# A two-layer graph network with experts on one core: the gate matrix becomes the loaded weight, and the routing pass is put in another order

## The chip, the cores and the metric

The kernel runs on one core of one Trainium2 chip. The metric is the device time of one launch in microseconds (us). The core has five engines that run side by side and meet at semaphores: TensorE (PE; its weight loads are shown as PEld), VectorE (DVE), ScalarE (ACT), GpSimd (POOL) and SyncE (SP, which here only starts transfers).

## What is computed

The input is x (4096 rows of 128) and an adjacency matrix (4096 x 4096). Four layers follow one another, each added to x: an attention over the graph, a recurrence of 30 steps, a second attention, and a mixture of eight experts. The change touches the last:

```python
H = gelu(xf @ W1 + b1)                       # xf: normalised rows, 128 features; H: 512
probs = softmax(H @ Wg + bg)                 # 8 experts
assign = argmax(probs)
y = H @ Wd[e] + bd[e]                        # e = assign
out = probs[e] * y
```

## The kernel before

The program is a row of stages, each a block in which all engines start together and end together: `normalise_a`, `prepare_weights`, the first attention, `recurrence`, `normalise_b` with two short ones, the second attention, then `choose_experts` (L1355) and `run_experts` (L1644). Rows are handled in 8 chunks of 512 rows, each of 4 tiles of 128.

`choose_experts` computes H for every chunk, finds each row's expert and its probability (the gate), and writes each row into a table in memory that is sorted by expert. PE's order for chunk c (loop at the end of its block, L1435): turn the normalised rows of chunk c+2 (L1394, 4 transposes), the hidden layer of chunk c+1 (L1404 to L1406: 4 blocks of 128 features, each three fp16 products of 512 columns), the logits of chunk c (L1414: 16 fp32 products, 4 tiles by 4 blocks, with a 128x128 piece of H as the loaded weight and 8 columns of the gate matrix moving past it), and the ranks of chunk c-1 (L1426, L1428: 14 small bf16 products that count how many earlier rows chose the same expert). ACT copies the turned rows to fp16 (L1453), applies the gelu to the four blocks (L1460) and the exponential to 32 logits a row group (L1467). DVE normalises rows (L176), takes the rest that the fp16 copy leaves (L1495), chooses (L1500 to L1516), finds the places (L1522 to L1530), sums the exponentials and writes the gate into the row (L1535 to L1540). In the first six chunks it also splits the experts' bias row into three bf16 parts, one step a chunk (L1547 to L1561). After the last chunk DVE computes the table of tiles (L1568 to L1596), and only then the last chunk's gate. POOL copies x beside the rows (L1623), one chunk after each chunk sent, and sends each chunk with four indirect transfers (L1630). Its last instruction waits until all of them have landed; 40 products without a use (L1445) stand at the end of PE's block.

The order is written out by hand, and each engine works through its own list in order. So an instruction that waits holds up everything behind it on its engine.

`run_experts` then loads 40 tiles of the sorted table in 10 groups of 4 (L1671), computes H again, and multiplies each tile by its own expert's matrix (L1707 to L1709, 12 products a tile). The bias is added by one product ahead of these, ones times the bias row: L1703, bf16, whose three used rows hold the three parts. The rows are scattered to the output by POOL (L1806).

`prepare_weights` (L727 on) scales weights, and a number of its DVE instructions run one after another from L745 to L804. Here the change adds instructions. In `recurrence`, SP issues eight long transfers that fill the sorted table with blank rows.

## Time and profile before

| | us |
|---|---|
| median of 3 runs | 1491.76 (1489.18 to 1499.67) |
| the profiled execution, its own time | 1487.03 |
| its span, first to last instruction | 1485.2 |
| mean granted TensorE clock | 0.953 |
| PE, DVE, ACT, POOL busy | 1322.9, 1276.3, 1117.0, 790.5 |

The profile is of one execution. A share of busy time says nothing on which engine holds a stage; that is read from the stage itself. `choose_experts` begins at 1296.0 us of the span, its last transfer is issued at 1377.9, and the tiles that `run_experts` loads first are asked for from 1382.5; its first product on PE starts at 1387.6.

### The profile page before, as it was taken

How to read it: one execution, taken by the hardware profiler on the slowest of the kernel's cores; microseconds unless marked ns; L12 is line 12 of the kernel's file. 1: busy time of each engine (PE TensorE's matmuls, PEld its weight loads, DVE VectorE, ACT ScalarE, POOL GpSimd, SP SyncE). 2: the span in 40 equal slices, each digit the busy share in tenths (PEclk: the TensorE clock that was granted, in tenths of full speed). 3: DMA queues.
4: the chain of work that ended last, by engine and by line, in shares of the span. 5: the costliest groups of instructions: out<-in, count | busy, mean ns of one | idle time of the engine just before them, and what ended most of it. 6: DMA issues, size and time to landing. Idle time of an engine off the chain costs nothing. (4 is left out here: it accounts for less than half of the span.)

```text
span 1485.2 us, 28525 instructions
## 1 busy us (share of the span) xinstructions
PE 1322.9 (89%) x7995; PEld 844.6 (57%) x7995; DVE 1276.3 (86%) x2255; ACT 1117.0 (75%) x1784; POOL 790.5 (53%) x1035
## 2 busy tenths in 40 slices
PE   5599999999968999999999966899999999699596
PEld 4344444444426888888888865344444444277374
DVE  6789999999979999999999975789999999756263
ACT  6477777777738999999999945787878878474473
POOL 4144554454537999999999963123332333226154
PEclk9799999999988999999999988999999999887898
DMA  6045555545519960000000020455555555002330
GB/s 253 1 170 198 187 185 195 186 181 198 198 47 335 335 206 0 0 0 0 0 0 0 0 114 1 144 196 199 197 177 193 196 198 198 1 26 77 95 100 23
DMA packets 64680, 185.95 MB, mean 125 GB/s; under 512 B 4190, under 2 KB 46434, under 8 KB 48116
## 3 DMA queue, kind: packets, MB, share of 16 engines
q1 hardware_dynamic: 61236, 178.40, 35.0%
q0 software_dynamic: 2816, 6.37, 1.2%
q10 hardware_dynamic: 576, 0.53, 0.1%
q8 instruction: 27, 0.44, 0.1%
q14 instruction: 25, 0.20, 0.0%
HBM read 144.71 MB, written 41.09 MB: 125 GB/s over the span
## 5 line engine op out<-in xcount | busy, mean ns | idle before, releaser
L907 PEld LDWEIGHTS r_p_y<-w_ffn,r_z_t 128*128 128x128 f32 x1920 | 255.1, 194 | 6.3
L907 PE MATMUL r_p_y<-w_ffn,r_z_t 128*128 128x128 f32 x1920 | 254.9, 276 | 0.0
L1017 POOL TENSOR_TENSOR r_stat<-r_stat,minus_half 128x4 f32<-128x4 f32 x240 | 242.1, 1009 | 18.8
L554 POOL TENSOR_TENSOR b_lo<-b_prob,b_hi 128x1024 f16<-128x1024 f32 x32 | 79.9, 2498 | 257.7 <-ACT b_hi L525 257.7
L598 DVE SCALAR_TENSOR_TENSOR b_prob<-b_adj,b_prob 128x1024 f32<-128x1024 int32 x128 | 188.2, 1474 | 25.1 <-ACT b_prob L518 24.8
L598 DVE SCALAR_TENSOR_TENSOR a_prob<-a_adj,a_prob 128x1024 f32<-128x1024 int32 x128 | 182.2, 1423 | 19.1 <-ACT a_prob L518 19.0
L518 ACT ACTIVATE b_prob<-b_p_s,shift,g_unit 128x1024 f32<-128x1024 f32 x128 | 154.1, 1204 | 52.9 <-PE b_p_s L454 52.7
L518 ACT ACTIVATE a_prob<-a_p_s 128x1024 f32<-128x1024 f32 x128 | 131.0, 1023 | 72.6 <-PE a_p_s L454 72.6
L976 DVE BATCH_NORM_STATS2 r_parts<-r_z 128x6 f32<-128x256 f32 x480 | 181.9, 421 | 1.3 <-ACT r_z L931 1.3
L554 POOL TENSOR_TENSOR a_lo<-a_prob,a_hi 128x1024 f16<-128x1024 f32 x32 | 81.6, 2549 | 180.7 <-ACT a_hi L525 180.7
L969 DVE SCALAR_TENSOR_TENSOR r_h<-r_tanh,r_p_y 128x512 f32<-128x512 f32 x240 | 164.3, 684 | 4.8 <-ACT r_tanh L927 2.2
L927 ACT ACTIVATE r_tanh<-r_p_y 128x512 f32<-128x512 f32 x240 | 143.6, 598 | 18.4 <-PE r_p_y L885 17.5
L525 ACT CAST a_hi<-a_prob 128x1024 f16<-128x1024 f32 x128 | 133.0, 1039 | 27.6 <-DVE a_prob L598 26.2
L931 ACT ACTIVATE r_z<-r_h 128x512 f32<-128x512 f32 x240 | 150.2, 626 | 3.1 <-DVE r_h L969 3.1
L896 PE MATMUL r_p_t<-early,r_z_unit 128*128 128x128 f32 x960 | 145.3, 275 | 0.0
L944 ACT COPY r_z_t<-r_p_t 128x512 f32<-128x512 f32 x240 | 138.1, 576 | 7.5 <-PE r_p_t L896 7.5
L525 ACT CAST b_hi<-b_prob 128x1024 f16<-128x1024 f32 x128 | 132.6, 1036 | 14.7 <-DVE b_prob L598 14.1
L606 DVE TENSOR_TENSOR a_lo<-a_prob,a_hi 128x1024 f16<-128x1024 f32 x96 | 128.2, 1335 | 0.0
L982 DVE TENSOR_TENSOR r_z_unit<-r_z,r_stat 128x256 f32<-128x256 f32 x240 | 114.1, 476 | 4.2 <-POOL r_stat L1017 4.2
L606 DVE TENSOR_TENSOR b_lo<-b_prob,b_hi 128x1024 f16<-128x1024 f32 x96 | 116.6, 1215 | 0.8
L896 PEld LDWEIGHTS r_p_t<-early,r_z_unit 128*128 128x128 f32 x960 | 114.2, 143 | 1.1 <-issue 1.1
L904 PE MATMUL r_p_y<-bias_ffn,ones_bf 128*128 128x512 bf16 x240 | 92.6, 386 | 23.1 <-ACT r_z_t L944 19.6
(297 smaller groups left out, 3048.9 us busy)
## 6 DMA issues: line engine op xcount, KB each, us to landing
a_adj<-in_adj_t SPq DMA_DIRECT2D x64, 1024.0 KB, 4.8
b_adj<-in_adj_t SPq DMA_DIRECT2D x64, 1024.0 KB, 4.8
sorted_rows<-blank SPq DMA_DIRECT2D x7, 4160.0 KB, 32.7
e_got<-sorted_rows SPq DMA_DIRECT2D x36, 130.0 KB, 2.1
sorted_rows<-blank SPq DMA_DIRECT2D x1, 4290.0 KB, 34.5
x_rows<-in_x SPq DMA_DIRECT2D x4, 512.0 KB, 7.1
wd_raw<-in_wd SPq DMA_DIRECT2D x1, 2048.0 KB
late<-in_late SPq DMA_DIRECT2D x1, 756.0 KB
```

The source lines that it names most:

```text
L518: nc.scalar.activation(prob[st][:], p_s[st % 2][:], ACT.Exp, bias=0.0 if is_a else k.shift[:, 0:1], scale=1.0 / UNIT ** 2 if is_a else k.g ...
L525: nc.scalar.copy(hi[st][:], prob[st][:]).then_inc(s["hi_ready"], 1)
L554: nc.gpsimd.tensor_tensor(lo[POOL_STEP][:], prob[POOL_STEP][:], hi[POOL_STEP][:], ALU.subtract).then_inc(s["lo_pool_ready"], 1)
L598: nc.vector.scalar_tensor_tensor(prob[st][:], adj[transfer % ADJ][:, st % 2, :], 0.0, prob[st][:], ALU.is_gt, ALU.mult).then_inc(s["masked ...
L606: nc.vector.tensor_tensor(lo[st][:], prob[st][:], hi[st][:], ALU.subtract).then_inc(s["lo_ready"], 1)
L896: last = nc.tensor.transpose(p_t[g % TB][:, P * t:P * t + P], z_unit[g][:, D * t:D * t + D], k.ident[:])
L907: last = nc.tensor.matmul(out[:, D * t:D * t + D], z_t[g % R][:, P * t:P * t + P], k.w_ffn[:], start=False, stop=(t == TPC - 1), skip_grou ...
L927: nc.scalar.activation(tanh[g % R][:], p_y[g % YB][:], ACT.Tanh).then_inc(s["tanh_ready"], 1)
L931: nc.scalar.activation(z[g][:], h[g % R][:], ACT.Silu).then_inc(s["z_ready"], 1)
L969: nc.vector.scalar_tensor_tensor(h[g % R][:], tanh[g % R][:], 0.01, p_y[g % YB][:], ALU.mult, ALU.add)\
L976: last = nc.vector.bn_stats(parts[g][:, i, :], tiles(z[g])[:, 2 * i:2 * i + 2, :].rearrange("p t d -> p d t"))
L1017: nc.gpsimd.tensor_tensor(stat[g][:, 1, :], stat[g][:, 0, :], k.minus_half[:], ALU.pow)\
```

## The change

In `choose_experts` the logits are computed the other way round: for each of the four blocks of H, a 128x32 weight (the block's 8 gate columns and 24 columns of zero) is loaded and the 512 rows of H move past it in fp32. The four results go to partitions 0, 32, 64 and 96 of one tile. ACT copies it to memory, and four fp32 products per chunk, each with a 128x128 piece of that copy as the loaded weight and 8 columns of a matrix of ones and zeros moving, add the four blocks and turn the result back to rows (`logit_rows`). The exponential is replaced: ACT computes t = tanh(x/2), and DVE takes 1/(1-t), their sum S, and 1/(2S-8), since e^x = 2/(1-t) - 1. Rows are turned three chunks ahead instead of two; choosing and ranking come a chunk later; gates are written before the table. POOL copies x for all chunks before it sends any. The bias row stays fp32 and is multiplied by ones in fp32, so the splitting goes. `prepare_weights` builds the two new constants. Semaphores of the first two stages are cleared by SP at the head of the recurrence; ten-odd semaphores on which transfers land, and a small tile, get a place of their own for the whole program.

```diff
...
+WIDE = 32
...
+            nc.vector.memset(k.wg_wide[:], 0.0).then_inc(s["wide"], 1)
+            nc.vector.tensor_reduce(k.fold[:], k.ident.rearrange("p (h e) -> p e h", e=WIDE), AX.X, ALU.add)
+            dve.wait_ge(s["wide"], 1)
+            nc.vector.tensor_copy(k.wg_wide[:, :, 0:E], wg.rearrange("p (h e) -> p h e", e=E))
...
+            for spent in k.spent:
+                sp.sem_clear(spent)
...
+        half, expo = (k.sb("c_" + n, [P, TPC, E], F32, ctx) for n in ("half", "expo"))
...
+        l_t = [k.sb(f"c_l_t{i}", [P, TPC * P], F32, ctx) for i in range(2)]
+        p_lt = k.ps("c_p_lt", [P, TPC * P], ctx)
+        p_small = k.ps("c_p_small", [P, 2 * TPC + 1, E], ctx)
+        p_l, p_rank = p_small[:, 0:TPC, :], p_small[:, TPC:2 * TPC + 1, :]
...
             def logits(c):
+
                 pe.wait_ge(s["gelu_ready"], HC * (c + 1))
+                if c > 0:
+                    pe.wait_ge(s["lt_kept"], c)
+                for h in range(HC):
+                    last = nc.tensor.matmul(p_lt[WIDE * h:WIDE * h + WIDE, :], k.wg_wide[:, h, :], hid[c % 2][:, h, :],
+                                            start=True, stop=True)
+                last.then_inc(s["lt_ready"], 1)
+
+            def logit_rows(c):
+
+                pe.wait_ge(s["lt_kept"], c + 1)
                 if c > 0:
                     pe.wait_ge(s["logits"], c)
                 for t in range(TPC):
-                    for h in range(HC):
-                        last = nc.tensor.matmul(p_l[:, t, :], hid[c % 2][:, h, P * t:P * t + P], k.wg[:, E * h:E * h + E],
-                                                start=(h == 0), stop=(h == HC - 1))
+                    last = nc.tensor.matmul(p_l[:, t, :], l_t[c % 2][:, P * t:P * t + P], k.fold[:, 0:E], start=True, stop=True)
                 last.then_inc(s["l_ready"], 1)
...
-            for c in range(CHUNKS):
-                if c + 2 < CHUNKS:
-                    turn_rows(c + 2)
+            turn_rows(2)
+            for c in range(CHUNKS + 2):
                 if c + 1 < CHUNKS:
                     hidden(c + 1)
-                logits(c)
-                if c > 0:
-                    ranks(c - 1)
-            ranks(CHUNKS - 1)
+                if c < CHUNKS:
+                    logits(c)
+                if c + 3 < CHUNKS:
+                    turn_rows(c + 3)
+                if 0 <= c - 1 < CHUNKS:
+                    logit_rows(c - 1)
+                if 0 <= c - 2 < CHUNKS:
+                    ranks(c - 2)
...
+            def gelu(c, h):
+                act.wait_ge(s["h_ready"], HC * c + h + 1)
+                if c > 1:
+                    act.wait_ge(s["lt_ready"], c - 1)
+                nc.scalar.activation(hid[c % 2][:, h, :], p_h[h][:], ACT.Gelu, bias=k.b1[:, h:h + 1],
+                                     scale=k.e_unit[:, 3:4]).then_inc(s["gelu_ready"], 1)
+
+            def keep(c):
+                act.wait_ge(s["lt_ready"], c + 1)
+                if c > 1:
+                    act.wait_ge(s["l_ready"], c - 1)
+                nc.scalar.copy(l_t[c % 2][:], p_lt[:]).then_inc(s["lt_kept"], 1)
+
+            def half_tanh(c):
+
                 act.wait_ge(s["shifts"], c + 1)
                 if c > 0:
-                    act.wait_ge(s["weighed"], 2 * c - 1)
-                nc.scalar.activation(expo[:], shifted[c % 2][:], ACT.Exp).then_inc(s["exps"], 1)
+                    act.wait_ge(s["weighed"], 5 * c - 4)
+                nc.scalar.activation(half[:], shifted[c % 2][:], ACT.Tanh, scale=0.5).then_inc(s["tanhs"], 1)
 
             front(0)
             front(1)
-            gelus(0)
-            for c in range(CHUNKS):
-                if c + 2 < CHUNKS:
-                    front(c + 2)
-                if c + 1 < CHUNKS:
-                    gelus(c + 1)
-                if c > 0:
-                    exps(c - 1)
-            exps(CHUNKS - 1)
+            for h in range(HC):
+                gelu(0, h)
+            front(2)
+            for c in range(CHUNKS + 2):
+                for h in range(HC):
+                    if c + 1 < CHUNKS:
+                        gelu(c + 1, h)
+                    if h == 1 and 0 <= c - 2 < CHUNKS:
+                        half_tanh(c - 2)
+                if c < CHUNKS:
+                    keep(c)
+                if c + 3 < CHUNKS:
+                    front(c + 3)
 
...
             def choose(c):
 
                 dve.wait_ge(s["l_ready"], c + 1)
-                nc.vector.tensor_tensor(logit[:].rearrange("p t e -> p (t e)"), p_l[:].rearrange("p t e -> p (t e)"),
+                nc.vector.tensor_tensor(logit[:].rearrange("p t e -> p (t e)"), p_l.rearrange("p t e -> p (t e)"),
...
                 dve.wait_ge(s["chosen"], 4 * c + 1)
                 if c > 1:
-                    dve.wait_ge(s["exps"], c - 1)
+                    dve.wait_ge(s["tanhs"], c - 1)
                 nc.vector.tensor_tensor(shifted[c % 2][:], logit[:], wide(red[:, 0, :]), ALU.subtract).then_inc(s["shifts"], 1)
...
             def weigh(c):
 
-                dve.wait_ge(s["exps"], c + 1)
+                dve.wait_ge(s["tanhs"], c + 1)
+                nc.vector.tensor_scalar(chosen[:, 2], half[:], -1.0, 1.0, ALU.mult, ALU.add).then_inc(s["weighed"], 1)
+                dve.wait_ge(s["weighed"], 5 * c + 1)
+                nc.vector.reciprocal(expo[:], chosen[:, 2]).then_inc(s["weighed"], 1)
+                dve.wait_ge(s["weighed"], 5 * c + 2)
                 nc.vector.tensor_reduce(red[:, 2, :], expo[:], AX.X, ALU.add).then_inc(s["weighed"], 1)
-                dve.wait_ge(s["weighed"], 2 * c + 1)
-                nc.vector.reciprocal(red[:, 3, :], red[:, 2, :]).then_inc(s["weighed"], 1)
-                dve.wait_ge(s["weighed"], 2 * c + 2)
+                dve.wait_ge(s["weighed"], 5 * c + 3)
+                nc.vector.tensor_scalar(red[:, 5, :], red[:, 2, :], 2.0, -float(E), ALU.mult, ALU.add).then_inc(s["weighed"], 1)
+                dve.wait_ge(s["weighed"], 5 * c + 4)
+                nc.vector.reciprocal(red[:, 3, :], red[:, 5, :]).then_inc(s["weighed"], 1)
+                dve.wait_ge(s["weighed"], 5 * c + 5)
                 nc.vector.tensor_copy(pack[c][:, :, TAG], k.tags[:, TPC * c:TPC * c + TPC])
                 nc.vector.tensor_scalar(pack[c][:, :, GATE], red[:, 3, :], k.e_back[:, 0:1], None, ALU.mult)\
                     .then_inc(s["to_row"], 1)
-
-            def bias_parts(step):
...
-            for c in range(3):
+            for c in range(4):
                 rows(c)
-            rows_low(0)
-            rows_low(1)
+                if 0 <= c - 1 < 2:
+                    rows_low(c - 1)
             for i in range(CHUNKS):
                 nc.vector.memset(pack[i][:, :, GATE + 1:ROW], 0.0)
-            for c in range(CHUNKS):
-                if c + 2 < CHUNKS:
-                    rows_low(c + 2)
+            rows_low(2)
+            for c in range(CHUNKS + 2):
+                if c + 4 < CHUNKS:
+                    rows(c + 4)
+                if 0 <= c - 2 < CHUNKS:
+                    places(c - 2)
+                if 0 <= c - 1 < CHUNKS:
+                    choose(c - 1)
                 if c + 3 < CHUNKS:
-                    rows(c + 3)
-                choose(c)
-                if c > 0:
-                    places(c - 1)
-                    weigh(c - 1)
-                if c < 6:
-                    bias_parts(c)
-            places(CHUNKS - 1)
+                    rows_low(c + 3)
+                if 0 <= c - 2 < CHUNKS:
+                    weigh(c - 2)
             table()
-            weigh(CHUNKS - 1)
...
-            copy_x(0)
-            copy_x(1)
             for c in range(CHUNKS):
-                if c + 2 < CHUNKS:
-                    copy_x(c + 2)
+                copy_x(c)
+            for c in range(CHUNKS):
                 send(c)
...
                     out, tile = p_y[q % 2][:, t, :], slice(P * t, P * t + P)
-                    nc.tensor.matmul(out, k.ones_bf[:], k.bd_parts[:, own[t]], start=True, stop=False)
+                    nc.tensor.matmul(out, k.ones[:], k.bd[:, own[t]], start=True, stop=False)
                     for h in range(HC):
...
-        k.bd_parts = k.sb("bd_parts", [P, E * D], BF16)
-        k.bd_rest = k.sb("bd_rest", [1, 2, E * D])
-        k.bd_mid = k.sb("bd_mid", [1, E * D], BF16)
...
+        k.wg_wide = k.sb("wg_wide", [P, HC, WIDE])
+        k.fold = k.sb("fold", [P, WIDE])
...
+        k.to_row = [k.sb(f"e_to_row{i}", [P, TPC], I32) for i in range(2)]
+        k.landed = {n: [k.sem(f"{n}{i}", ctx) for i in range(count)]
+                    for n, count in (("a_adj_in", ADJ), ("b_adj_in", ADJ), ("m_adj_in", 1), ("c_sent", 1),
+                                     ("e_got_in", GOT), ("e_stored", 2))}
```

## Rows read from the trace of the kernel before

**Rows 1.** Windows: stretch, length, busy time of each engine, granted clock, DMA

```profile
1320.00:1327.00 7.00, 7.00 (x65) 5.67 (x65) 5.26 (x22) 5.58 (x7) 2.27 (x2) 1.00 0.06 20
1356.50:1366.00 9.50, 7.73 (x62) 7.64 (x60) 4.90 (x28) 0.23 (x1) 5.18 (x6) 0.50 0.20 74
...
1401.26:1473.50 72.24, 69.39 (x644) 51.76 (x644) 41.74 (x89) 49.05 (x78) 36.21 (x36) 0.98 0.23 68
```

**Rows 2.** Timeline of PE, one chunk: start, length, engine, line, operation, count

```profile
1320.34 0.19 PE L1426 MATMUL c_p_rank<-c_one_hot,before_row 128*128 128x8 bf16 x2
...
1320.70 0.64 PE L1394 MATMUL c_p_ft<-early,c_pack 128*128 128x128 f32 x4
1321.17 0.38 PE L1404 MATMUL c_p_h<-c_f_hi,w_hi 128*128 128x512 f16 x1
...
1323.76 3.63 PE L1414 MATMUL c_p_l<-late,c_hid 128*128 128x8 f32 x32
...
1327.25 0.19 PE L1426 MATMUL c_p_rank<-c_one_hot,before_row 128*128 128x8 bf16 x2
```

**Rows 3.** Timeline of POOL: the first chunk's sends, and the last

```profile
1324.41 1.31 POOL L1630 DMA_INDIRECT sorted_rows<-c_pack,c_to_row  x1 [26.71 <-DVE c_pack L1540]
1326.01 0.96 POOL L1630 DMA_INDIRECT sorted_rows<-c_pack,c_to_row  x1 [0.30 <-issue]
...
1376.98 0.96 POOL L1630 DMA_INDIRECT sorted_rows<-c_pack,c_to_row  x1 [0.30 <-issue]
```

**Rows 4.** Timeline: the first and the last logits, and the last gate

```profile
1308.63 3.82 PE L1414 MATMUL c_p_l<-late,c_hid 128*128 128x8 f32 x32
...
1356.59 6.97 PE L1414 MATMUL c_p_l<-late,c_hid 128*128 128x8 f32 x32
...
1372.15 0.23 DVE L1540 TENSOR_SCALAR c_pack<-c_red,e_back 128x4 f32<-128x4 f32 x1
```

**Rows 5.** Timeline of PE: fp32 products of 256 columns at full clock

```profile
33.83 1.99 PE L358 MATMUL a_p_kq<-early,a_f_t 128*128 128x256 f32 x8 [1.74 <-ACT a_f_t L337]
```

**Rows 6.** Timeline of ACT and DVE, one chunk

```profile
1327.43 0.19 DVE L1500 TENSOR_TENSOR c_logit<-c_p_l,late 128x32 f32<-128x32 f32 x1 [1.30 <-PE c_p_l L1414]
...
1328.27 0.58 ACT L1453 CAST c_f_hi<-c_p_ft 128x512 f16<-128x512 f32 x1 [0.68 <-PE c_p_ft L1394]
...
1328.76 0.18 DVE L1522 TENSOR_TENSOR c_place<-c_p_rank,c_taken 128x32 f32<-128x32 f32 x1
1328.88 1.28 ACT L1460 ACT_TABLE_LOAD   x1
...
1330.08 0.17 DVE L1535 TENSOR_REDUCE c_red<-c_expo 128x4 f32<-128x32 f32 x1
1330.17 2.78 ACT L1460 ACTIVATE c_hid<-c_p_h,late,e_unit 128x512 f32<-128x512 f32 x4
...
1331.55 0.69 DVE L1495 TENSOR_TENSOR c_f_lo<-c_p_ft,c_f_hi 128x512 f16<-128x512 f32 x1
...
1332.16 1.11 DVE L176 TENSOR_SCALAR c_pack<-x_rows,x_stats,rstd 128x128 f32<-128x128 f32 x4
...
1334.26 0.23 ACT L1467 ACTIVATE c_expo<-c_shifted 128x32 f32<-128x32 f32 x1
```

**Rows 7.** Timeline of DVE in `prepare_weights`

```profile
62.12 4.41 DVE L750 TENSOR_REDUCE w_own<-wd_raw 128x1 f32<-128x4096 f32 x1
```

**Rows 8.** Waits of SP's queue: who waited for whom, us in total, times, longest

```profile
SPq L851 <- PEq L851: 350.7, 1, 350.7
```

**Rows 9.** Timeline of PE in `run_experts`: a bias product and its neighbours

```profile
1457.35 0.22 PE L1709 MATMUL e_p_y<-wd_hi,e_hid_lo 128*128 x1
1457.41 0.23 PE L1703 MATMUL e_p_y<-bd_parts,ones_bf 128*128 x1
1457.53 0.22 PE L1707 MATMUL e_p_y<-wd_hi,e_hid_hi 128*128 x1
```

**Rows 10.** Groups by line over the whole trace: fp32 products of 128 columns

```profile
L907 PE MATMUL r_p_y<-w_ffn,r_z_t 128*128 128x128 f32 x1920 | 254.9, 276 | 0.0
```

More of the change, by code:

```diff
@@ L62 @@
 NOWHERE = 2.0 * N
+GOT = 5
+WIDE = 32
 BLANKS = 8
@@ L77, in __init__ @@
         self.nc, self.ctx, self.io = nc, ctx, io
+        self.spent = []
     def sb(self, name, shape, dt=F32, ctx=None):
@@ L86, in sem, with many, once @@
         return ctx.enter_context(self.nc.semaphore(name))
+    def many(self, prefix, names, ctx):
+        return {n: self.sem(prefix + n, ctx) for n in names}
+    def once(self, prefix, names, ctx):
+        s = self.many(prefix, names, ctx)
+        self.spent += s.values()
+        return s
 def columns(tensor, widths):
@@ L125, in adjacency @@
     return ([k.sb(f"{tag}adj{i}", [P, 2, 2 * CHUNK], I32, ctx) for i in range(ADJ)],
-            [k.sem(f"{tag}adj_in{i}", ctx) for i in range(ADJ)])
+            k.landed[tag + "adj_in"])
 def prefetch(k, sp, adj, adj_in):
@@ L142, in row_stats @@
     names = ("measured", "inverting")
-    s = {n: k.sem(tag + n, ctx) for n in names}
+    s = (k.once if tag == "ax_" else k.many)(tag, names, ctx)
     s["variance"] = k.sb(tag + "variance", [P, 2, TPC], F32, ctx)
@@ L197, in normalise_a @@
                  "inverted", "unit_ready", "t_ready", "hi_ready", "lo_ready")
-        s = {n: k.sem("a_" + n, ctx) for n in names}
+        s = k.once("a_", names, ctx)
         x_in = [k.sem(f"x_in{i}", ctx) for i in range(X_PARTS)]
@@ L733, in prepare_weights @@
         names = ("scaled", "bias", "qk", "first", "second", "squared", "columns", "rooted", "bounds", "owned",
-                 "all_ready", "e_scale")
-        s = {n: k.sem("w_" + n, ctx) for n in names}
+                 "all_ready", "e_scale", "wide")
+        s = k.once("w_", names, ctx)
         wd = k.wd[:].rearrange("p c e d -> p (c e d)")
@@ L1325, in _ @@
                             dve.wait_ge(s["s_free"], n + 2)
-                            dve.wait_ge(s["adj_in"], 8 * (n + 2 - half))
+                            dve.wait_ge(adj_in, 8 * (n + 2 - half))
                             dve.wait_ge(s["run_step"], 2 * n + c + 1)
@@ L1378, in choose_experts @@
         p_h = [k.ps(f"c_p_h{i}", [P, CHUNK], ctx) for i in range(HC)]
-        p_l = k.ps("c_p_l", [P, TPC, E], ctx)
-        p_rank = k.ps("c_p_rank", [P, TPC + 1, E], ctx)
-        names = ("f_ready", "ft_ready", "ft_hi", "ft_lo", "h_ready", "gelu_ready", "l_ready", "logits", "shifts", "exps",
-                 "choices", "chosen", "placed", "bias_part", "weighed", "x_copied", "rank_ready", "to_row", "taken")
+        l_t = [k.sb(f"c_l_t{i}", [P, TPC * P], F32, ctx) for i in range(2)]
+        p_lt = k.ps("c_p_lt", [P, TPC * P], ctx)
+        p_small = k.ps("c_p_small", [P, 2 * TPC + 1, E], ctx)
+        p_l, p_rank = p_small[:, 0:TPC, :], p_small[:, TPC:2 * TPC + 1, :]
+        names = ("f_ready", "ft_ready", "ft_hi", "ft_lo", "h_ready", "gelu_ready", "lt_ready", "lt_kept", "l_ready", "logits", "shifts", "tanhs",
+                 "choices", "chosen", "placed", "weighed", "x_copied", "rank_ready", "to_row", "taken")
         s = {n: k.sem("c_" + n, ctx) for n in names}
-        sent = k.sem("c_sent", ctx)
+        sent = k.landed["c_sent"][0]
         block = ctx.enter_context(nc.Block())
@@ L1453, in front @@
                 nc.scalar.copy(f_hi[c % 2][:], p_ft[c % 2][:]).then_inc(s["ft_hi"], 1)
-            def gelus(c):
-                for h in range(HC):
-                    act.wait_ge(s["h_ready"], HC * c + h + 1)
-                    if c > 1:
-                        act.wait_ge(s["l_ready"], c - 1)
-                    nc.scalar.activation(hid[c % 2][:, h, :], p_h[h][:], ACT.Gelu, bias=k.b1[:, h:h + 1],
-                                         scale=k.e_unit[:, 3:4]).then_inc(s["gelu_ready"], 1)
-            def exps(c):
+            def gelu(c, h):
[10 more added lines that the diff above has]
+            def half_tanh(c):
                 act.wait_ge(s["shifts"], c + 1)
                 if c > 0:
-                    act.wait_ge(s["weighed"], 2 * c - 1)
-                nc.scalar.activation(expo[:], shifted[c % 2][:], ACT.Exp).then_inc(s["exps"], 1)
+                    act.wait_ge(s["weighed"], 5 * c - 4)
+                nc.scalar.activation(half[:], shifted[c % 2][:], ACT.Tanh, scale=0.5).then_inc(s["tanhs"], 1)
             front(0)
             front(1)
-            gelus(0)
-            for c in range(CHUNKS):
-                if c + 2 < CHUNKS:
-                    front(c + 2)
-                if c + 1 < CHUNKS:
-                    gelus(c + 1)
-                if c > 0:
-                    exps(c - 1)
-            exps(CHUNKS - 1)
+            for h in range(HC):
[11 more added lines that the diff above has]
+                    front(c + 3)
         @block.vector
@@ L1633, in _, with run_experts @@
             pool.wait_ge(k.blanked, 16 * BLANKS)
-            copy_x(0)
-            copy_x(1)
             for c in range(CHUNKS):
-                if c + 2 < CHUNKS:
-                    copy_x(c + 2)
+                copy_x(c)
+            for c in range(CHUNKS):
                 send(c)
             pool.wait_ge(sent, 16 * TPC * CHUNKS)
-def run_experts(k, order, routed):
+def run_experts(k, order, routed, to_row):
     nc = k.nc
-    RING = 5
+    RING = GOT
     with ExitStack() as ctx:
@@ L1652, in run_experts @@
         done = [k.sb(f"e_done{i}", [P, TPC, D], F32, ctx) for i in range(2)]
-        to_row = [k.sb(f"e_to_row{i}", [P, TPC], I32, ctx) for i in range(2)]
         p_ft = [k.ps(f"e_p_ft{i}", [P, TPC * P], ctx) for i in range(2)]
@@ L1658, in run_experts @@
         s = {n: k.sem("e_" + n, ctx) for n in names}
-        got_in = [k.sem(f"e_got_in{i}", ctx) for i in range(RING)]
-        stored = [k.sem(f"e_stored{i}", ctx) for i in range(2)]
+        got_in, stored = k.landed["e_got_in"], k.landed["e_stored"]
         block = ctx.enter_context(nc.Block())
@@ L1820, in experts @@
         choose_experts(k, order, routed)
-        run_experts(k, order, routed)
+        run_experts(k, order, routed, k.to_row)
 def build(nc, io):
```

25 lines of the change are left out of this document (4 added, 21 removed).

## The prediction

> **What bounds the kernel now.** The edits lie in two late stages, so the shares over the span say little; I read stretches of these stages, first in the windows. In 1320 to 1327 PE is busy for all of its 7.00 us at full clock, DVE for 5.26, ACT for 5.58: PE holds the middle of `choose_experts` [rows 1]. PE's timeline gives a chunk in parts: ranks 1320.34 to 1320.70 (0.36), transposes to 1321.17 (0.47), hidden layer to 1323.76 (2.59), logits to 1327.25 (3.49, or 0.109 for each of 32 records, two per fp32 product), 6.91 in all [rows 2]. The logits are the largest part and the one that is replaced.
>
> What ends the stage is not PE. POOL's timeline [rows 3] has the first send at 1324.41 and the last at 1376.98 to 1377.94. One send takes 0.96 and 0.30 of issue, so a chunk of four takes 5.04 and eight take 40.3. That POOL's list spans 53.5 is because it waits for gates. The last gate is written at 1372.15, behind the table, and its sends begin 1.04 later [rows 3, 4]. At the end the clock is low: 1356.5 to 1366 is at 0.50, which is 1.2 of 2.4 GHz [rows 1], and the last 32 logit records take 6.97 instead of 3.63 [rows 2, 4]; PE had been busy up to the fall, but half of it with products of 8 columns.
>
> `run_experts` is PE's as well: 69.39 busy of 72.24 [rows 1].
>
> **The change part by part.**
>
> *The gate products.* Call their time in a chunk L. A record of 256 fp32 columns starts 0.23 after the one before ((1.99 - 0.38) / 7, with 0.38 for the last) [rows 5], so one of 512 takes about 0.445, and four products are eight records. One after another that is 3.56. If the four column groups ran side by side, it would be the two records of one product, 0.89. No row shows a product on a part of the array beside another, so these are the ends. I take 2.2, the middle: it is also what comes out if the two records of one product stay in order and only neighbours of different groups overlap (five record times, 5 x 0.445). Four groups side by side are no gift: each product's own two records lie between it and the next group.
>
> The Trainium skill ("TensorE: Matmul & The Clock Gate", Part 3) says that products on different column groups run concurrently and gives 2.38x for three of them. By it L would be near 0.9 to 1.5. It also says ("TensorEngine Tiling (Array Packing)", Key Properties) that a change of tiling mode drains the engine, which happens twice a chunk here. No row of this case bears on either.
>
> *The rest of PE's chunk.* Added: four fp32 products of 8 columns, eight records of 0.109, 0.87. Transposes, hidden layer and ranks stay. A chunk is 0.47 + 2.59 + 0.87 + 0.36 = 4.29 plus L: 6.5 at L = 2.2, against 6.91.
>
> *The other engines in a chunk* [rows 6]. ACT: gelus 2.78, front copy 0.58, copy of the logits 0.58 (same size), tanh 0.23 in the exponential's place: 4.2, if no table is loaded. Before, two loads of 1.28 came on top; they go only if tanh is served by the gelu's table. No row shows the two together, so ACT lies between 4.2 and 6.7. I take 4.2, and since PE bounds at 6.5 this is worth nothing by itself. DVE: choose 1.33 (1327.43 to 1328.76, seven small instructions of 0.19), places 1.32, the rest of fp16 0.69, rows 1.11, and the gate from 4 to 7 small instructions, 1.4: 5.9. The bias split (about 0.7 a chunk) goes. POOL: 5.04, its copies now ahead. So PE stays the bound down to L = 1.6, DVE from there to below.
>
> A new wait: tanh of chunk c-2 stands between the gelus of chunk c+1 and waits until DVE has begun the gate of chunk c-3, which comes behind choose and the fp16 rest. That is some 3.6 after PE begins the chunk, while ACT is ready at 2.2. Two gelus, the logit copy and the next front copy queue behind it, end about 6.6 after PE's start, and PE needs the third gelu's bank only 1.3 into its next chunk. Hidden, with over 2 us to spare.
>
> *When the stage ends.* The first logits start at 1308.63 [rows 4]; up to there nothing changes but the order of copies and of one transpose. From there PE does L and transposes, then a chunk without ranks (3.93 + L), then a full one: ranks of chunk 0 end at 1308.63 + 0.47 + 3.93 + 4.29 + 3L = 1317.3 + 3L. Places, choose, fp16 rest and gate take DVE 4.7, a send begins 1.0 later: first send at 1323.0 + 3L, which is 1329.6, 5.2 later than now, since gates come two chunks behind. Sends of later chunks come one PE chunk apart. Two more full chunks and two without transposes (3.82 + L) bring PE to 1333.5 + 7L = 1348.9; the gate of chunk 4 is ready 4.0 after that and is sent from 1354. The last chunks need little from PE (no hidden layer), so their gates wait for POOL and not the reverse: four chunks of sends back to back, 20.2, end at 1358.7 + 7L = 1374.1. Before, it was 1377.94. Gain 3.8. The gain has a floor under it: POOL can't end before 1323.0 + 3L + 40.3, which for L = 0.9 is 1366.0, a gain of 11.9. For L = 3.56 the formula gives 1383.6, a loss of 5.7. The table (4.2 of DVE ahead of the last gate) goes off this path, but POOL's list stands in its place, and the low clock at the end is hidden by POOL too.
>
> *Constants in `prepare_weights`.* A fill, a reduction and a copy, about 0.2 each (the small ones above take 0.19), ahead of the 4.41 reduction in DVE's list [rows 7]; DVE is the engine that ends this stage, so 0.6 is paid. From nothing to 1.0.
>
> *Semaphore clears and places.* Some thirty on SP ahead of the blank transfers; SP waits 350.7 at the end of that stage [rows 8], so nothing, and if each took 0.1 the transfers would still have 350 us of cover. POOL's eight early copies may stretch DVE's first rows by a few tenths; 0.
>
> *The fp32 bias product.* Before, from its start to the next product is 0.12 (1457.41 to 1457.53) [rows 9]. Now it is two fp32 records. In the recurrence such records of 128 columns come every 0.133 (254.9 / 1920) [rows 10]; the cheapest fp32 record of any row is 0.109 [rows 2]. So 0.266, with 0.218 as the lower end; the upper, if load and product don't overlap, is twice 0.133 + 0.109, 0.48. 40 products by 0.266 - 0.12 are 5.8 (3.9 to 14). PE bounds these groups, nothing hides it.
>
> **Sum.** -3.8 + 0.6 + 5.8 = +2.6: 1487.03 becomes 1489.6. The profiled execution is 4.7 under the median of the runs, so on the median 1491.76 + 2.6 = 1494.4.
>
> **Rivals.** (1) *Full overlap of the groups*, L = 0.9: stage -11.9, sum -5.5, 1486.3. For it speaks that different columns of the array are used; against it, the paired records. (2) *No overlap*: the eight records stream one after another, PE's chunk is 7.85 and longer than now. It decides from L above 2.7, where the stage stops gaining. Stage +5.7, sum +12.1, 1503.9: slower, though under 1%. For it: every fp32 record seen waits for the one before. (3) *The clock*: it fell in the stage although PE was busy [rows 1]. If products with 32 loaded columns hold it down too, a chunk at 1.2 GHz costs up to 6.5 more (logit records 6.97 for 3.63, [rows 2, 4]); with four of the chunks so, +26 less the 3 that low clock costs now, 1517. Against it: with 512 columns moving, far less of PE's time than before goes to 8-column products. (4) *The tables stay*: ACT at 6.7 a chunk passes PE's 6.5, and the tanh in the middle of the gelus then delays the copies: some 7.2 a chunk, +0.7 for seven, 1499. The skill ("ScalarE: Activation LUTs", Table sets) lists tanh with exp and with sigmoid, and the gelu in a set apart; by that list two loads a chunk would stay.
>
> **How the numbers follow.** The profile can tell about 1% (15 us) from no change. Chances: forecast 0.42, (1) 0.21, (2) 0.19, (3) 0.10, (4) 0.08. The forecast and (1), (2), (4) all lie within 1%; only (3), and (2) with a dear bias product, is slower by more; faster by over 1% would need 15 us where POOL's floor leaves 11.9, less 4.5 at least for bias and constants, and is left for the scatter of the runs (3 runs spread over 10 us). So 0.07 / 0.80 / 0.13. Range: from (1) less that scatter, 1481, to (2) plus it, 1508.
>
> **What would show it.** Starts of the gate products: 3.56, 2.2 or 0.9 for eight records; PE's chunk 6.5; no table load after the first gelu; POOL's first send near 1330 and its last near 1374, without gaps in the last four chunks; groups in `run_experts` 0.6 longer. It is wrong if the stage ends before 1366, if PE's clock stands at 0.5 in the middle chunks, or if the bias products cost nothing.

## The result, and the profile after

The changed kernel takes 1481.09 us (median of 8 runs, 1478.28 to 1483.33), the kernel before 1488.87 us on the same chip (8 runs, 1484.20 to 1499.67). The ratio is 0.9947, with a 95% interval of 0.9925 to 0.9969: a small gain of 7.8 us, where 2.6 us of loss were forecast. The profiled execution took 1482.3 us, its span is 1480.5 us.

PE's timeline of the kernel after, one chunk of `choose_experts` (start, length, engine, line, operation, count), answers [rows 2]:

```profile
1332.90 0.38 PE L1427 MATMUL c_p_h<-c_f_hi,w_lo 128*128 128x512 f16 x1
1333.21 1.06 PE L1435 MATMUL c_p_lt<-c_hid,wg_wide 128*32 128x512 f32 x8
1334.21 0.66 PE L1415 MATMUL c_p_ft<-early,c_pack 128*128 128x128 f32 x4
1334.70 0.96 PE L1445 MATMUL c_p_small<-fold,c_l_t 128*128 128x8 f32 x8
1335.51 0.19 PE L1456 MATMUL c_p_small<-c_one_hot,before_row 128*128 128x8 bf16 x2
```

The eight gate records are through 1.00 us after they begin (1333.21 to 1334.21), where 32 logit records took 3.49. The windows of two chunks, and of the end of the stage (stretch, length, busy time of PE, PEld, DVE, ACT and POOL, granted clock, DMA), answer [rows 1]:

```profile
1324.85:1330.18 5.33, 5.33 (x48) 2.88 (x48) 4.35 (x23) 3.24 (x6) 0.00 (x0) 1.00 0.00 0
1330.18:1335.51 5.33, 5.33 (x48) 2.88 (x48) 4.37 (x22) 3.96 (x8) 3.93 (x4) 1.00 0.21 75
1346.20:1366.00 19.80, 14.56 (x101) 7.93 (x94) 16.06 (x82) 1.16 (x4) 15.16 (x16) 0.74 0.31 108
```

A chunk is 5.33 us, for 6.91 before, and PE is still full in it. POOL's timeline answers [rows 3]:

```profile
1299.83 4.51 POOL L1651 COPY c_pack<-x_rows 128x512 f32<-128x512 f32 x8 [0.50 <-SPq L1377]
1330.67 1.31 POOL L1658 DMA_INDIRECT sorted_rows<-c_pack,c_to_row  x1 [26.33 <-DVE c_pack L188]
1332.28 0.96 POOL L1658 DMA_INDIRECT sorted_rows<-c_pack,c_to_row  x1 [0.30 <-issue]
...
1370.49 0.96 POOL L1658 DMA_INDIRECT sorted_rows<-c_pack,c_to_row  x1 [0.30 <-issue]
```

The 32 sends run from 1330.67 to 1371.45, 40.8 us, in one chain without a gap. I call the time from POOL's first copy to the end of its last send the stage: it was 81.97 us (from 1295.97 to 1377.94) and is 71.62, a difference of 10.35 us between these two executions. The kernel before began the stage with this line:

```profile
1295.97 1.72 POOL L1623 COPY c_pack<-x_rows 128x512 f32<-128x512 f32 x3 [0.50 <-SPq L1358]
```

Not all of the 10.35 us is the change's. In this one execution of the kernel before the clock was down for a while under the last chunk's hidden layer (a granted 0.84 over 1345.00 to 1356.50): products come 0.42 apart that at full clock come 0.21 apart.

```profile
1349.72 0.63 PE L1404 MATMUL c_p_h<-c_f_hi,w_hi 128*128 128x512 f16 x1
1350.14 0.63 PE L1405 MATMUL c_p_h<-c_f_lo,w_hi 128*128 128x512 f16 x1
```

One experiment below (the kernel before with constant columns) has the same code in this stage. Its granted clock was 1.00 over the like stretch (1346.00 to 1357.50), and its stage took 79.04 us, 2.9 less. Its first and last line:

```profile
1296.95 1.73 POOL L1623 COPY c_pack<-x_rows 128x512 f32<-128x512 f32 x3 [0.50 <-SPq L1358]
1375.03 0.96 POOL L1630 DMA_INDIRECT sorted_rows<-c_pack,c_to_row  x1 [0.31 <-issue]
```

The changed kernel's code of this stage took 71.62, 71.01 and 71.29 us in three traces (the profile after, and the runs below with the bias twice and with constant columns and the fp32 bias). So the gain in the stage is 9.2 us in the mean, and 7.4 to 11.0 by the pair that one takes. `run_experts` gives part of it back. From its first transposition to the end of POOL's last issue it took 92.74 us and takes 94.61. Its timeline answers [rows 9]:

```profile
1450.61 0.22 PE L1733 MATMUL e_p_y<-wd_hi,e_hid_lo 128*128 x1
1450.67 0.48 PE L1727 MATMUL e_p_y<-bd_rows,ones 128*128 x2
1450.99 0.22 PE L1731 MATMUL e_p_y<-wd_hi,e_hid_hi 128*128 x1
1451.05 0.22 PE L1732 MATMUL e_p_y<-wd_lo,e_hid_hi 128*128 x1
...
1451.78 0.48 PE L1727 MATMUL e_p_y<-bd_rows,ones 128*128 x2
```

From the bias product to the next one is now 0.32, for 0.12. Yet the tile takes 1.11 us (1450.67 to 1451.78), as before: the twelve products behind the bias have closed up from 0.99 to 0.79. That is the surprise that half of the experiments are about.

Two more steps of the prediction are in ACT's timeline. The first gelu's load is the only one of a table in the stage, and the tanh waits for DVE, then runs between gelus:

```profile
1306.48 1.28 ACT L1492 ACT_TABLE_LOAD   x1
...
1331.38 1.45 ACT L1492 ACTIVATE c_hid<-c_p_h,late,e_unit 128x512 f32<-128x512 f32 x2 [0.46 <-PE c_p_h L1427]
1333.73 0.23 ACT L1506 ACTIVATE c_half<-c_shifted 128x32 f32<-128x32 f32 x1 [0.91 <-DVE c_chosen L1578]
1333.87 1.43 ACT L1492 ACTIVATE c_hid<-c_p_h,late,e_unit 128x512 f32<-128x512 f32 x2
```

The stage began 3.9 us later in this execution than in the one before. In the eleven other executions below, of both kernels' kinds, it began between 1295.33 and 1298.09, so most of the 3.9 is scatter of the stages ahead, which the change hardly touches; this is why stages are compared below by their length.

### The profile page after: what moved, and what is told of

Read it like the earlier page. It is cut to its first block and busy times, and to the rows that moved or that the text cites. A ratio compares the mean times of both kernels' runs of the same rounds, so it can differ in the third digit from the quotient of the medians.

```text
span 1480.5 us, 28347 instructions
## 1 busy us (share of the span) xinstructions
PE 1296.1 (88%) x7847; PEld 824.5 (56%) x7907; DVE 1277.0 (86%) x2275; ACT 1105.5 (75%) x1780; POOL 790.7 (53%) x1035
## 5 line engine op out<-in xcount | busy, mean ns | idle before, releaser
L477 PE MATMUL a_p_o<-a_hi,row_hi 128*128 128x512 f16 x256 | 97.1, 379 | 14.8 <-DVE a_lo L618 14.1
```

## The experiments

Each run has its whole time beside the kernel before on the same chip (1488.8, 1487.0 and 1486.9 us in the three groups of runs), and from its trace the length of the stage, of `run_experts`, or of both, as the question asks. Each is one trace; the old code of the stage differs by 2.9 us between two traces, the new one by 0.6 between three. The code cuts show the lines that matter, not each line of an edit.

**One column group.** All four gate products accumulate in the same 32 columns; the copy and the four products behind it then take these 32 rows only.

```
-  p_lt[WIDE * h:WIDE * h + WIDE, :] ... start=True, stop=True
+  p_lt[0:WIDE, :] ... start=(h == 0), stop=(h == HC - 1)
```

> The changed kernel (1481.1 us) with its four gate products of a chunk accumulating one after the other into the same 32 columns of TensorE instead of side by side in four column groups; nothing else differs, and the output is the same. Theory 'the groups really overlap': the eight records of a chunk, 1.0 us in the changed kernel, take 8 x 0.445 = 3.6 us or a little less; TensorE's chunk grows from 5.33 to 7.9 us and becomes the bound of the stage instead of GpSimd's sends; the first send starts some 3 x 2.6 = 7.7 us later and the sends come in gaps of 7.9 us, so the dispatch stage (from GpSimd's first copy to its last send, 71.6 us) becomes 86 to 89 us and the whole 1495 to 1499 us: the overlap alone is worth more than the whole gain. Rival 'the eight records would be short in any case, as the loaded weight has 32 columns and not 128': they stay under 2 us, the stage stays under 76 us and the whole under 1486 us.

PE's timeline of this run:

```profile
1330.74 3.62 PE L1435 MATMUL c_p_lt<-c_hid,wg_wide 128*32 128x512 f32 x8
1334.29 0.66 PE L1415 MATMUL c_p_ft<-early,c_pack 128*128 128x128 f32 x4
```

Eight records take 3.55 us, so the rival by which a weight of 32 columns is short in any case falls. The stage is 88.83, the whole 1497.59 us, ratio to before 1.0063 (1.0040 to 1.0085): slower than before. Without the overlap, the new way of multiplying out the gates loses time; with it, the changed kernel is some 16 us faster than this run.

**Two column groups.** First and third product in one group, second and fourth in the other.

```
+  p_lt[WIDE * (h % 2):WIDE * (h % 2) + WIDE, :] ... start=(h < 2), stop=(h > 1)
```

> The changed kernel with the four gate products of a chunk in two column groups of TensorE, the first and third in one, the second and fourth in the other. If the time of the eight records goes with the number that share a group (1.0 us for four groups, 3.6 for one), they take 1.8 to 2.0 us, TensorE's chunk 6.2 us and the stage 75 to 78 us (by the prediction's line 1358.7 + 7L for its end: 4 to 5 us over the sends' floor); the whole 1485 to 1488 us. If two groups already overlap as well as four, the stage stays under 73 us; if neighbours issued one after the other in different groups don't overlap unless all four groups are in use, it takes 86 us or more.

```profile
1328.21 1.91 PE L1435 MATMUL c_p_lt<-c_hid,wg_wide 128*32 128x512 f32 x8
1330.05 0.66 PE L1415 MATMUL c_p_ft<-early,c_pack 128*128 128x128 f32 x4
```

1.84 us, a stage of 77.98 and 1487.87 us, ratio 1.0002 (0.9979 to 1.0025). With one, two and four groups the records take 3.55, 1.84 and 1.00: the time goes with the number of records in one group. With four groups what is left is the time of two records, as many as one fp32 product has.

**Half of the sends.** Two of the four sends of a chunk; half of the routed rows are left out.

```
-  for t in range(TPC):
+  for t in range(TPC // 2):
```

> The changed kernel with two of the four GpSimd sends of a chunk; it leaves out the other half of the routed rows. In the changed kernel the 32 sends follow each other without a gap from the first to the last (40.8 us), 5.1 us a chunk against TensorE's 5.33. Theory 'GpSimd's sends set the end of the stage': with 16 sends the last one ends with the other engines' last chunk: VectorE's last weighing, which in the changed kernel is 7.5 us ahead of the last send's end. The stage takes 71.6 - 7.5 + 2.5 = 66 to 67 us. If the other engines set it, the stage stays over 70 us.

The stage fell to 61.85 us, 9.8 less, the one run took 1470.83 us. That the sends end the stage holds; my price didn't. I had counted from DVE's last work at 1363.94, which is the table and not a gate: the sends never wait for it. In this run too DVE's table ends after the last send, at 1360.24 + 0.18 against 1359.58:

```profile
1358.62 0.96 POOL L1658 DMA_INDIRECT sorted_rows<-c_pack,c_to_row  x1 [0.30 <-issue]
```

**The exponential back.** ScalarE's Exp in place of the tanh, and VectorE's two operations in place of five; everything else as changed.

```
-  nc.scalar.activation(half[:], shifted[c % 2][:], ACT.Tanh, scale=0.5)
+  nc.scalar.activation(half[:], shifted[c % 2][:], ACT.Exp)
```

> The changed kernel with the exponential taken from ScalarE's Exp again instead of the tanh, in the new order of work; the five VectorE operations a chunk that make it from a tanh are two again. If the two table loads of a chunk (2.6 us) come back, ScalarE needs 3.7 + 2.6 = 6.3 to 6.7 us a chunk where TensorE needs 5.33, and the stage of 71.6 us gets 6 to 10 us longer, the whole 1487 to 1491 us, nearly all of the gain. If the loads hide in the time in which ScalarE waits anyway (its share is 0.70 of a chunk): 1481 to 1483 us.

ACT's timeline of this run, and the sends that waited:

```profile
1326.81 1.28 ACT L1506 ACT_TABLE_LOAD   x1
1328.10 0.23 ACT L1506 ACTIVATE c_half<-c_shifted 128x32 f32<-128x32 f32 x1
1328.35 1.28 ACT L1492 ACT_TABLE_LOAD   x1
1329.65 1.45 ACT L1492 ACTIVATE c_hid<-c_p_h,late,e_unit 128x512 f32<-128x512 f32 x2
...
1333.42 1.28 ACT L1506 ACT_TABLE_LOAD   x1
```

```profile
1334.24 0.96 POOL L1652 DMA_INDIRECT sorted_rows<-c_pack,c_to_row  x1 [1.25 <-DVE c_pack L1583]
1340.84 0.96 POOL L1652 DMA_INDIRECT sorted_rows<-c_pack,c_to_row  x1 [1.84 <-DVE c_pack L1583]
```

The loads come back and ScalarE, with no gap, sets a chunk of 6.61 us (1326.81 to 1333.42). The stage is 75.66, 4.0 longer than with the tanh, the whole 1486.07 us, ratio 0.9981 (0.9954 to 1.0008). That is less than the 6 to 10 expected; my reading is that the last chunks' gates still come ahead of their sends, so that a part of the gaps is caught up.

**The tanh alone.** The kernel before with this one part.

> The kernel before with one part of the change alone: ScalarE's tanh and the five VectorE operations in place of the exponential. Its two table loads a chunk (2.6 us) go. Theory 'TensorE's 6.91 us a chunk set the stage before, ScalarE's loads were hidden': the stage stays 82.0 us within 1 us, the whole 1488 to 1489 us. Rival 'the loads were in the chain, as ScalarE was as full as TensorE (14.5 of 16 us)': the stage gets 2 to 6 us shorter, the whole 1483 to 1487 us.

The stage is 80.55 us, between the two traces of the old code (79.04 and 81.97); the whole is 1491.39 us, ratio 1.0025 (0.9988 to 1.0063), above what either theory gave and no gain that can be told. Beside the trace of the old code whose clock stood alike, the stage is 1.5 longer. In the old order PE's 6.91 a chunk hid ScalarE's 6.7. So the parts aren't additive: the tanh gains nothing that these traces show before the gates are shortened, and 4.0 us of stage after.

**The bf16 bias back.** Product and splitting of the row as before.

```
-  nc.tensor.matmul(out, k.ones[:], k.bd[:, own[t]], start=True, stop=False)
+  nc.tensor.matmul(out, k.ones_bf[:], k.bd_parts[:, own[t]], start=True, stop=False)
```

> The changed kernel with one part undone: the bias product of the 40 tiles of the expert pass in bf16 again, from the three bf16 rows whose making goes back on VectorE. Theory 'TensorE's array bounds these groups' (the recorded prediction): each tile gets 0.146 us shorter, the period of a group of four tiles falls from 7.61 to 7.0 us, the whole by 5.8 to 1475 us. Rival 'a tile is bounded by the sequencer that feeds TensorE, and the fp32 product's longer time in the array lies behind it' (the run with the product twice, whose groups take 7.65 us, speaks for it): the twelve products spread out to 0.99 us again, the period of a group is 7.5 to 7.55 us as in the kernel before, and the whole is 0 to 2 us less than the changed kernel: 1479 to 1481 us.

1479.26 us, ratio 0.9938 (0.9911 to 0.9965), not to be told from the changed kernel. The trace can tell: `run_experts` takes 92.53, and the windows of six middle groups in this run, then in the kernel after:

```profile
1400.93:1446.03 45.10, 45.04 (x410) 32.81 (x408) 28.30 (x60) 34.23 (x55) 24.24 (x25) 1.00 0.31 93
```

```profile
1402.38:1447.85 45.47, 45.43 (x433) 35.06 (x432) 28.29 (x60) 34.26 (x55) 24.24 (x25) 1.00 0.32 92
```

45.10 and 45.47: 24 fp32 products cost 0.37 us at full clock, 0.015 each. The kernel before shows the same 45.10. The undone part has another side. With the splitting back on VectorE the stage is 72.71, 1.1 to 1.7 longer than in the three traces without it: the fifth send now waits 0.89 for its gate. So the fp32 row saves about 1.1 us in the stage and loses about 2 in `run_experts`, and the whole hardly moves.

**The fp32 bias twice.** The first one is overwritten by the second.

```
+  nc.tensor.matmul(out, k.ones[:], k.bd[:, own[t]], start=True, stop=True)
   nc.tensor.matmul(out, k.ones[:], k.bd[:, own[t]], start=True, stop=False)
```

> The changed kernel with the fp32 bias product of each of the 40 tiles issued twice, the first one overwritten by the second. Rival theory 'a slack of some 0.2 us a tile hid the first fp32 bias product and is now used up': the second one costs its full 0.2 to 0.27 us, 8 to 11 us in all, the whole 1489 to 1492 us. If there is slack left, or the real price of the fp32 product is what the changed kernel shows in these tiles (under 0.05 us a tile): 0 to 3 us more, 1481 to 1484 us. Recorded theory (array bound, 0.27 us each): 10.6 us.

Both theories by which the second product is paid in full fall; the case that I had named last, 0 to 3 us, is the nearest: 1478.26 us, ratio 0.9929 (0.9905 to 0.9952), no dearer than the changed kernel. Its `run_experts` takes 93.74. Its six middle groups take 45.91 us, 0.44 more for 24 more products. PE's timeline shows where the rest went:

```profile
1448.45 0.44 PE L1727 MATMUL e_p_y<-bd_rows,ones 128*128 x2
1448.72 0.39 PE L1728 MATMUL e_p_y<-bd_rows,ones 128*128 x2
1448.95 0.22 PE L1732 MATMUL e_p_y<-wd_hi,e_hid_hi 128*128 x1
1449.00 0.22 PE L1733 MATMUL e_p_y<-wd_lo,e_hid_hi 128*128 x1
...
1449.62 0.44 PE L1727 MATMUL e_p_y<-bd_rows,ones 128*128 x2
```

The two bias products take 0.50 us, as the recorded price says. But now the twelve others follow at 0.055 us each, 0.67 in all, where they took 0.79 with one fp32 bias and 0.99 with the bf16 one. A tile is 1.17 us. So with one bias product PE's array was not what bounded the tile: work put into it is paid by products that no longer come late. With two, every product of the tile follows at its own length, so no slack is left in it.

**Constant columns.** What makes them late? Each product takes its matrix's columns from a register, and PE's queue shows register operations with the products. Two lines' own lists in the kernel after (engine, operation, count: least, median, most ns; PEldq is the queue that feeds PE's weight loads):

```profile
L1727 PEldq FUSED_REGOPS  x40: 42/42/47, 1395.0 to 1466.4; - x40
...
L1731 PEldq FUSED_REGOPS  x160: 42/49/56, 1395.2 to 1467.4; - x160
L1731 PEld LDWEIGHTS e_p_y<-wd_hi,e_hid_hi x160: 95/98/151, 1395.4 to 1468.4; 128*128 128x128 f16 x160
```

That is five a tile; L1732 has four more a tile, of another kind (ALU_OP, 32 ns). The kernel before has nine a tile too, four and five. Two runs take the columns from constants, five tiles an expert; both leave out the choice of the matrix by the tile's expert. The first has the bf16 bias of the kernel before, the second the fp32 bias of the changed one.

```
-  own = [ds(pe.value_load(order[0:1, j:j + 1], ...), D) for j in ...]
+  own = [slice(D * (j // 5), D * (j // 5) + D) for j in ...]
```

> The kernel before (bf16 bias) with the columns of the expert's matrix taken from constants, five tiles an expert, in place of the value read from the table of the order: it leaves out the choice of the matrix by the tile's expert, and with it the registers in the products' addresses. Theory 'the sequencer with its register operations bounds a tile': the period of a tile falls from 1.11 us towards the array's 13 x 0.055 = 0.72 us, a group of four from 7.52 to 6.0 to 6.4 us, the whole by 10 to 13 us to 1476 to 1479 us. Theory 'the array bounds it' (the recorded prediction): the group stays 7.5 us, the whole within 1 us of 1488.8.

> The changed kernel (fp32 bias) with the same constant columns, which leaves out the same choice. If the sequencer was what hid the fp32 product, taking the registers away uncovers it: a tile takes 0.27 + 12 x 0.055 = 0.93 us, a group 6.8 us, 0.6 to 0.8 us more than the run with constant columns and the bf16 bias, and the gain against the changed kernel is only 7 us (1474 us). If the fp32 product is cheap by itself, the groups of the two are alike within 0.15 us.

The first: 1480.62 us, ratio 0.9944 (0.9916 to 0.9971), `run_experts` 85.18. The second: 1471.20 us, ratio 0.9873 (0.9806 to 0.9941), `run_experts` 85.40. PE's timelines, of the first and of the second:

```profile
1437.05 0.22 PE L1707 MATMUL e_p_y<-wd_lo,e_hid_hi 128*128 128x128 f16 x1
1437.11 0.22 PE L1708 MATMUL e_p_y<-wd_hi,e_hid_lo 128*128 128x128 f16 x1
1438.14 0.39 PE L1691 MATMUL e_p_h<-e_f_hi,w_hi 128*128 128x512 f16 x1 [0.81 <-DVE e_f_lo L1769]
```

```profile
1430.45 0.44 PE L1726 MATMUL e_p_y<-bd_rows,ones 128*128 128x128 f32 x2
1430.73 0.22 PE L1730 MATMUL e_p_y<-wd_hi,e_hid_hi 128*128 128x128 f16 x1
...
1431.34 0.22 PE L1732 MATMUL e_p_y<-wd_hi,e_hid_lo 128*128 128x128 f16 x1
1431.54 0.39 PE L1715 MATMUL e_p_h<-e_f_hi,w_hi 128*128 128x512 f16 x1
```

With the same products and no register in their addresses every product follows the last by 0.055, and no register operation is left on their lines. So the registers, with the loads that fill them, were what held the tile at 1.11 us; the two were taken away together, and no run tells them apart. A group falls from 7.52 to 6.92 us, not to the 6.0 to 6.4 that I expected: PE now waits 0.81 us a group for the fp16 rest of the next rows, at the end of a chain through ScalarE and VectorE. In the second run PE shows no such idle time, only a step of 0.20 (1431.34 to 1431.54): the fp32 bias products have filled the wait. The two runs' groups are alike to 0.01 us, as the second theory of the last run had it, but for another reason than a cheap product: it takes 0.28 us there.

**Gates one chunk earlier.** From the profile after it is plain what a faster version needs: the sends are one chain, so the first one must start earlier. PE multiplies out the logits' rows of chunk c-1 ahead of the hidden layer of c+1 and its ranks right behind; VectorE chooses, places and weighs the same chunk in one turn. The order of the calls, shortened:

```
-  logit_rows(c - 1); ranks(c - 2)      (behind turn_rows(c + 3))
+  logit_rows(c - 1); hidden(c + 1); ranks(c - 1); logits(c); turn_rows(c + 3)
-  rows(c + 4); places(c - 2); choose(c - 1); rows_low(c + 3); weigh(c - 2)
+  choose(c - 1); rows(c + 4); places(c - 1); weigh(c - 1); rows_low(c + 3)
```

> The changed kernel with the softmax, the choice and the places of a chunk done one chunk earlier: TensorE multiplies out the logits' rows ahead of the next hidden layer and the ranks right after it, VectorE chooses, places and weighs the same chunk in one turn. Theory 'the stage is the first send plus 8 x 5.1 us of GpSimd sends': TensorE's chunk stays 5.33 us, the first send starts 5 us earlier, the last ends 5 us earlier if the engines keep up, and the whole is 1476 us. Rival 'TensorE's or VectorE's own chunk sets the stage': the added waits (ranks right behind the choice, weighing right behind the tanh) stretch the chunk to 6 us or more, the sends get gaps and the stage ends where it ended, within 2 us (1479 to 1483 us), or later.

1474.53 us, ratio 0.9901 (0.9879 to 0.9923), the stage 67.33. The first send starts 22.8 us into the stage and not 30.8; of these 8 us 4.3 are left at the end, since a chunk now takes 5.70 us and the sends get gaps again:

```profile
1328.65 0.96 POOL L1657 DMA_INDIRECT sorted_rows<-c_pack,c_to_row  x1 [0.30 <-issue]
1330.55 0.95 POOL L1657 DMA_INDIRECT sorted_rows<-c_pack,c_to_row  x1 [0.94 <-DVE c_pack L1589]
```

Both theories were half right: gain as in the first, gaps as in the second. What sets the 5.70 was not tested.

**The same with the bf16 bias.**

> The version that the runs point to: gates and places one chunk earlier (that run: 1474.5 us, stage 67.3 us) and the bias product in bf16 (that run: 1.8 us less in the expert pass). If the two add up, the stage takes 67 to 68 us, the expert pass 92.7 us, the whole 1472 to 1473.5 us. If the making of the bf16 rows, some 3 us of VectorE in the stage, comes into the chain of choice, ranks and places that now sets its 5.7 us a chunk, the stage gets 1 to 3 us longer and the whole is 1474 to 1476 us.

1474.45 us, ratio 0.9932 (0.9917 to 0.9948), the stage 67.37 and `run_experts` 93.01. The lengths add up as expected (0.0 in the stage, 2.0 less in `run_experts`); the whole times don't show it. The version with early gates is the one to keep: its median is 6.6 us under the changed kernel's and 14.3 under the kernel before.

## Why the prediction was wrong

The direction was wrong: +2.6 forecast, -7.8 measured. Two terms were mis-sized, in the same direction: the gate products, by most of the difference, and the bias product.

**L, the gate products: the step that failed.** I took 2.2 us between 0.89 and 3.56, with the argument that two records of one product stand between it and the next group, so that only neighbours overlap. It is 1.00. The one-group run gives the upper end (3.55). The two-group run has 1.84 and excludes my rule, by which two groups and four would have been alike. Rival (1) was the case. The Trainium skill ("TensorE: Matmul & The Clock Gate", Part 3) has column groups concurrent, 2.38x for three; the trace agrees and is better, 3.55 / 1.00 for four. The drain at a change of tiling mode ("TensorEngine Tiling (Array Packing)", Key Properties) would be at most 0.1 us here: the first gate record starts 0.31 us after the last hidden product, where hidden products follow each other by 0.21.

**The stage's arithmetic was close, given L.** My lines, counted from the stage's start at 1295.97, were 62.7 + 7L for the end and a floor of 67.3 + 3L from the sends. For the measured L of 3.55, 1.84 and 1.00 they give 87.6, 75.6 and 70.3; the runs took 88.83, 77.98 and 71.62. First send: 27.0 + 3L gives 37.7, 32.5 and 30.0, measured 38.2, 33.6 and 30.8. So the lines end 1.2 to 2.4 us early. PE's chunk of 4.29 + L came out too, 5.33 for 5.29. One part of the path did not: by my sum DVE needs 5.9 a chunk and would set the pace from L = 1.6 down, but with L at 1.00 DVE went round in 5.33 (1325.38 to 1330.71) and PE stayed full. The gain between the two profiled executions was 10.35 and not 3.8, with 11.9 as the most that my floor left. My 1377.94 for the end before also held the low clock under the last hidden layer, which I did not see. With the 79.04 us of the other trace of this code it would have ended near 1375.0, and against that my 1374.1 is a gain of 0.9 and not of 3.8.

**The fp32 bias: right price, wrong place to pay it.** I wrote that PE bounds these groups and nothing hides it, 5.8 us. The price in the array holds (0.32 from the bias to the next product, or 0.27 where nothing else is late, for 0.12). But PE being busy 69.39 of 72.24 us [rows 1] didn't mean that its array was full: in [rows 9] the product before the bias starts 0.06 ahead of it, and the one after it 0.12 later, uneven steps that were on the page and that I read as prices. The cost at full clock is 0.37 us in six groups. Over all of `run_experts` it is 1.82: the mean of the six traces with one fp32 bias and register columns is 94.82 (94.44 to 95.10), that of the four with the bf16 one 93.00 (92.53 to 93.72). Most of it falls in the last group, 6.25 us for 4.90 in the mean of the same traces, where the granted clock is down. Windows of its first two tiles, after and then before:

```profile
1463.12:1466.59 3.47, 3.47 (x29) 3.34 (x29) 0.00 (x0) 0.00 (x0) 2.56 (x4) 0.54 0.06 22
```

```profile
1468.65:1471.38 2.73, 2.73 (x26) 2.62 (x27) 0.00 (x0) 0.00 (x0) 2.12 (x3) 0.56 0.09 27
```

At a granted 0.54 and 0.56, near 1.2 of 2.4 GHz, two tiles take 3.47 us for 2.73, 0.37 more each: in these the array bounds the tile again and the fp32 product is paid. The run with the bias twice speaks for the clock: its last group had a granted 1.00 and took 4.89 us, with two fp32 products a tile, where the kernel after, at 0.70, took 5.62 with one. No run changed the clock alone. And I gave the end of the splitting no gain in the stage, though it is worth about 1.1 us there.

**What held.** The tables are gone: tanh and gelu run from one load, so rival (4) is out, and the run with the exponential shows its price in this order, 4.0 us of stage, for the 4.9 that I gave it. That these are near each other is luck: I had 0.7 more in each of seven chunks, and the chunk grew by 1.28, of which a part was caught up. The table sets in the Trainium skill ("ScalarE: Activation LUTs", Table sets), which put tanh with exp and sigmoid and the gelu in a set apart, would have made it true; here the trace decides. The tanh's wait for DVE is there, 12.9 us in seven waits, and costs nothing: PE is full beside it. The rival of the clock didn't come, 1.00 in the middle chunks, and 0.74 near the end stays hidden behind the sends. The constants in `prepare_weights` cost 0.45 in the profiled execution, for 0.6.

Sum with the measured terms: -10.35 + 0.45 + 1.82 = -8.1 with the stage before as profiled, and -7.4 + 0.45 + 1.82 = -5.1 with the other trace of its code. The -7.8 of the medians lies between. No run has the new order alone (rows three chunks ahead, copies first, choosing a chunk later, the table last), so its share of the gain isn't shown; the one-group run has all of it and a stage longer than before. The kernel before was also some 3 us faster in its eight runs than in the three that I started from, so the forecast of 1494 was 13 us high and not 10.

## What to carry to other kernels

An engine that the profile shows busy all through may be full of its own lateness: look at the steps between like instructions, and where they are uneven (0.055, 0.12) or longer than the same instruction's elsewhere, added work may be nearly free, and taking work out of the array gives little. Where the cost of the new form isn't in the trace and one mechanism halves or quarters it, make the case split by that mechanism and don't take the middle. And once a chain on another engine sets the end of a stage, only an earlier start or a shorter chain helps.

## What the runs showed of the hardware

- fp32 products with 32 loaded columns and 512 moving ones, side by side in one, two and four column groups of TensorE: 3.55, 1.84 and 1.00 us for eight records.
- Products of 128 columns whose operand's columns come from a register: twelve of fp16 and one of bf16 in a tile took 1.11 us; from a constant they follow each other by 0.055, and the register operations on PE's queue (nine a tile: of 42 to 61 ns, and of some 32) are gone.
- With registers, an fp32 product of 128 columns in place of the bf16 one made a tile 0.015 us longer at full clock, though it takes 0.28 of the array; in a last group at a granted 0.54 to 0.56, two tiles took 3.47 us for 2.73.
- Gelu and tanh alternate without a table load; gelu and exponential load 1.28 us twice a chunk, and the next activation starts 0.01 to 0.02 us after each load.
